# Two buffers for the low half of key and query tiles, and another order of the transfers beside them

## The edit

`qk_lo` gets a second buffer, used in turn. The semaphore that counted both stores becomes one for the high store and one for each low buffer. `qk_hi` is written when the high store of the tile before has landed and its `qk_lo` has been computed; `qk_lo` when the low store of two tiles before has landed. The stack loads wait for the two stores of their own tile as before. In the queue the order weight half 0, weight half 1, high store, low store becomes weight half 0, high store, low store, weight half 1.

```diff
-        qk_lo = sb("qk_lo", [P, L], FP32R)
+        qk_lo = sb("qk_lo", [P, 2, L], FP32R)
...
-            def load_weights(tile):
+            def load_weights(tile, part):
...
-                for part in range(2):
-                    sp.dma_start(w_tile[:, i % WS, part].bitcast(FP32), w_scratch[w, :, part]).then_inc(
-                        w_loaded[i % WS][part], FULL)
+                sp.dma_start(w_tile[:, i % WS, part].bitcast(FP32), w_scratch[w, :, part]).then_inc(
+                    w_loaded[i % WS][part], FULL)
...
                 sp.wait_ge(hi_out, i + 1)
-                sp.dma_start(kept[0], qk_hi[:, :].bitcast(FP32)).then_inc(halves_kept, FULL)
+                sp.dma_start(kept[0], qk_hi[:, :].bitcast(FP32)).then_inc(hi_kept, FULL)
                 sp.wait_ge(lo_out, i + 1)
-                sp.dma_start(kept[1], qk_lo[:, :].bitcast(FP32)).then_inc(halves_kept, FULL)
+                sp.dma_start(kept[1], qk_lo[:, i % 2].bitcast(FP32)).then_inc(
+                    lo_kept[i % 2], FULL)
...
-                sp.wait_ge(halves_kept, 2 * FULL * (PLAN.qk[kind, g // NG, g % NG] + 1))
+                i = PLAN.qk[kind, g // NG, g % NG]
+                sp.wait_ge(hi_kept, FULL * (i + 1))
+                sp.wait_ge(lo_kept[i % 2], FULL * (i // 2 + 1))
...
                 if tile and tile[0] in "QK":
-                    load_weights(tile)
+                    load_weights(tile, 0)
                 tile = PLAN.tile(y - 1)
                 if tile and tile[0] in "QK":
                     keep_halves(tile)
                     if PLAN.qk[tile] < 2:
                         stack(tile[0], 0)
+                tile = PLAN.tile(y + 1)
+                if tile and tile[0] in "QK":
+                    load_weights(tile, 1)
...
                     if i:
-                        act.wait_ge(halves_kept, 2 * FULL * i)
+                        act.wait_ge(hi_kept, FULL * i)
+                        act.wait_ge(lo_out, i)
...
                     dve.wait_ge(proj_done, PLAN.no[tile] + 1)
-                    dve.wait_ge(halves_kept, 2 * FULL * i)
+                    dve.wait_ge(hi_kept, FULL * i)
+                    dve.wait_ge(lo_out, i)
...
                 dve.wait_ge(hi_out, i + 1)
+                if i >= 2:
+                    dve.wait_ge(lo_kept[i % 2], FULL * (i // 2))
                 nc.vector.scalar_tensor_tensor(
-                    out=qk_lo[:, :], in0=bank(tile), scalar=b_, in1=qk_hi[:, :].bitcast(FP32),
+                    out=qk_lo[:, i % 2], in0=bank(tile), scalar=b_, in1=qk_hi[:, :].bitcast(FP32),
```

More of the change, by code:

```diff
@@ L254, in xattn_program @@
         max_loaded = [sem(f"max_loaded{n}") for n in range(SS)]
-        halves_kept, minus_ones = sem("halves_kept"), sem("minus_ones")
+        hi_kept = sem("hi_kept")
+        lo_kept = [sem(f"lo_kept{n}") for n in range(2)]
+        minus_ones = sem("minus_ones")
         q_stacked = [sem(f"q_stacked{n}") for n in range(SS)]
```

## The program it belongs to

```python
Q = split_heads(query @ Wq.T + bq)          # 16 x 512 x 512 inputs, 512 x 512 weights
K = split_heads(key @ Wk.T + bk)
V = split_heads(value @ Wv.T + bv)
scores = einsum('bhqd,bhkd->bhqk', Q, K) / sqrt(32)
attn = softmax(where(mask == 0, -1e9, scores))
ctx = einsum('bhqk,bhkd->bhqd', attn, V)
x = ctx @ Wo.T + bo + query
return layernorm(x) * ln_g + ln_b
```

## Baseline

| | before |
|---|---|
| median of three runs | 1682.52 us (1680.51 to 1682.59) |
| the profiled execution, its span | 1682.58 us, 1680.8 us |
| TensorE busy (span) | 1608.1 us, 96% |
| ScalarE, GpSimd, VectorE busy (span) | 80%, 84%, 70% |
| TensorE busy between 100 and 1550 us | 1427.22 of 1450 us, granted clock 1.00 |
| ScalarE busy between 624 and 634 us | 9.41 of 10.00 us |
| issue to landing, median: `qk_hi`, `qk_lo` stores, weight halves | 2.9, 3.7, 3.2 us |

### Its profile

How to read it: one execution, slowest core, us unless ns; L and a number is a source line. 1 busy time by engine, 2 the same in 40 slices (tenths; PEclk the granted TensorE clock), 3 DMA queues, 4 the chain that set the end, 5 groups by cost and what they waited for, 6 DMA issues and landing times.

```text
span 1680.8 us, 25568 instructions
## 1 busy us (share of the span) xinstructions
PE 1608.1 (96%) x7997; PEld 1029.3 (61%) x7997; DVE 1168.9 (70%) x2852; ACT 1349.6 (80%) x1555; POOL 1408.6 (84%) x875
## 2 busy tenths in 40 slices
PE   7879999999999999999999999999999999999986
PEld 5546666666666666666666666666666666665633
DVE  6647767767777676777767677676777767676744
ACT  3668888887889788788888878888888888878772
POOL 5558888898889989889898988989898997988683
PEclk9999999999999999999999999999999999999977
DMA  7886676776767677586777757667676867757401
GB/s 250 249 252 193 166 225 183 208 220 175 242 164 235 182 214 221 159 241 175 220 197 202 217 166 233 192 209 218 170 231 169 241 179 202 225 171 220 102 9 69
DMA packets 197479, 327.58 MB, mean 195 GB/s; under 512 B 39264, under 2 KB 39264, under 8 KB 197344
## 3 DMA queue, kind: packets, MB, share of 16 engines
q1 hardware_dynamic: 197344, 325.94, 66.5%
HBM read 236.72 MB, written 89.13 MB: 194 GB/s over the span
## 4 chain that ended last, share of the span: by engine, by line
PE 78%; DMA 12%; DVE 6%; POOL 2%; issue 1%; ACT 1%; SPq 0%; DVEq 0%; ACTq 0%; POOLq 0%
PE proj_bank L1099 37%; PE ring L973 12%; PE exp_banks L988 12%; PE ctx_bank L1004 12%; DMA stack_scratch<-qk_lo 11%; DVE qk_lo L817 2%; PE ring L1024 2%; DVE ring L776 2%; PE ring L1033 1%; DVE qk_hi L814 1%; DMA b_all<-ln_b_dram 1%; ACT qk_hi L663 1%; POOL total L497 1%; PE ctx_bank L1099 0%; POOL c_lo L475 0%
## 5 line engine op out<-in xcount | busy, mean ns | idle before, releaser
L776 DVE CUSTOM_DVE_ANT_0 ring<-ring,bias 128x512 f32<-128x512 f32 x1024 | 690.5, 711 | 308.0 <-PE ring L973 306.7
L643 ACT ACTIVATE probs<-exp_banks 128x1024 f32<-128x1024 f32 x512 | 524.5, 1025 | 226.2 <-PE exp_banks L988 223.9
L614 ACT CAST exp_banks<-biasT 128x1024 f32<-128x1024 bf16 x512 | 520.7, 1017 | 23.1
L973 PE MATMUL ring<-k_stack,q_stack 96*128 96x512 f32 x1024 | 333.3, 403 | 15.4 <-DVE maxes L776 10.9
L988 PE MATMUL exp_banks<-q_stack,k_stack 98*128 98x512 f32 x1024 | 327.6, 402 | 3.0 <-ACT exp_banks L614 3.0
L505 POOL TENSOR_TENSOR total<-total,probs 128x1024 f32<-128x1024 f32 x126 | 299.4, 2400 | 10.0 <-ACT probs L643 1.2
L497 POOL TENSOR_TENSOR total<-total,probs 128x2048 f32<-128x2048 f32 x63 | 290.4, 4609 | 11.5 <-ACT probs L643 2.9
L497 POOL TENSOR_TENSOR total<-probs 128x2048 f32<-128x2048 f32 x63 | 289.5, 4596 | 0.0
L1004 PE MATMUL ctx_bank<-probs,v 128*32 128x512 f32 x2048 | 278.5, 616 | 0.7 <-DVE recipT L843 0.7
L973 PEld LDWEIGHTS ring<-k_stack,q_stack 96*128 96x128 f32 x1024 | 194.8, 191 | 75.5 <-DVE maxes L776 25.0
L988 PEld LDWEIGHTS exp_banks<-q_stack,k_stack 98*128 98x128 f32 x1024 | 194.0, 191 | 58.5 <-issue 9.2
(11 more groups left out here) (131 smaller groups left out, 2248.8 us busy)
## 6 DMA issues: line engine op xcount, KB each, us to landing
w_tile<-w_scratch SPq DMA_DIRECT2D x240, 256.0 KB, 3.2
k_stack<-stack_scratch SPq DMA_DIRECT2D x192, 256.0 KB, 4.6
q_stack<-stack_scratch SPq DMA_DIRECT2D x192, 256.0 KB, 6.6
stack_scratch<-qk_hi SPq DMA_DIRECT2D x128, 256.0 KB, 2.9
stack_scratch<-qk_lo SPq DMA_DIRECT2D x128, 256.0 KB, 3.7
c_raw<-cT_dram SPq DMA_DIRECT2D x64, 256.0 KB, 3.7
x_raw<-xT_dram SPq DMA_DIRECT2D x64, 256.0 KB, 4.7
mask_raw<-mask_dram SPq DMA_DIRECT2D x64, 256.0 KB, 4.6
```

The source lines that it names most:

```text
L614: nc.scalar.copy(exp_banks[:, 2 - 2 * wave:4 - 2 * wave, :], biasT[:, kc:kc + 1, :].to_broadcast([P, 2, L])).then_inc(seeded, 1)
L643: nc.scalar.activation(probs[:, u % PS, 2 - 2 * wave:4 - 2 * wave, :], exp_banks[:, 2 - 2 * wave:4 - 2 * wave, :], ACT.Exp).then_inc(exps, 1)
L776: nc.vector.tensor_tensor_reduce(out=ring[:, n % 2], in0=ring[:, n % 2], in1=bias[:, c], scale=1.0, scalar=LOWEST, op0=ALU.subtract, op1=A ...
L973: nc.tensor.matmul(ring[:, n % 2], q_stack[0:3 * D, at, c * P:(c + 1) * P], k_stack[0:3 * D, at, :], start=True, stop=True).then_inc(ring_ ...
```

## On the chip

Run time went down by 1.2%.

The changed kernel takes 1663.09 us (median of five runs, 1662.57 to 1664.21), against 1682.52 us for the kernel before in the same comparison (1679.06 to 1685.25): a ratio of 0.9875, with a 95% interval of 0.9858 to 0.9891, or 19.4 us less.

A forecast was written before the change was run, and what follows sets the result against it. TensorE, busy 1427 of 1450 us in the steady stretch, was taken to bound the kernel; 18 to 19 of about 22 us idle before projections would go: 1682.5 - 18.5 = 1664 us, range 1658 to 1674 us.

The forecast's parts named there:

- The main cause: qk_hi waits until the low store of the tile before has landed (21.6 us VectorE, 17.2 us ScalarE), freeing TensorE's bank late.
- The size of the sum: Of about 22 us of TensorE's idle time before projections, 18 to 19 us were expected to go.
- The part of the order: In the queue, the high store has only one weight half ahead of it; no separate size given.
- The second buffer: With two low buffers qk_hi waits only for the high store, issued 1.19 us earlier, median landing 2.9 against 3.7 us.
- ScalarE as what gives some back: Between 624 and 634 us ScalarE, busy 9.41 of 10.00 us, can't follow a faster TensorE without lagging; evacuations may come later.
- The danger: Later weight halves arrive late: 0.5 us on each of 75 tiles, less the gain, about 1700 us; chance of slower 0.03.

## Afterwards

### Why the prediction was right

Forecast were 1664 us and a range of 1658 to 1674 us; measured were 1663.09 us, a ratio of 0.9875 (0.9858 to 0.9891) to the kernel before.

**The main cause holds.** In the kernel before, one semaphore counted the stores of both halves, so the next `qk_hi` waited for the low store, which was issued 0.9 us after the high one on average (1.19 us in the tile that the prediction read): 38.8 us of waits on VectorE and ScalarE, passed on to TensorE as 22.0 us of idle time before projections. Over these 34 waits it landed 1.25 us after the high one on average. Waiting for the high store instead is what brings most of the time: with that alone (old order of transfers, one low buffer) the kernel took 1669.45 us where the kernel before took 1683.97 us on the same chip, 14.5 us less. The waits of TensorE for `qk_lo` fell from 22.0 to 7.2 us there, and to 3.9 us in the whole change; of the 38.8 us of waits on the other two engines 12.5 us were left, for the high store. The Trainium skill, "Perfetto Trace Analysis", section "Identifying Performance Opportunities", says that a gap which repeats on the engine that should be saturated can mean too few buffers. The trace agrees that there was such a gap (some 1.5 us in each of 15 sequences), but what closed most of it was a finer semaphore.

**The size of the sum holds.** 18 to 19 of 22 us were to come. TensorE's wait for `qk_lo` fell by 22.0 - 3.9 = 18.1 us, and the median by 19.4 us. That it came out so close is partly luck: the reason given for the 3 to 4 us that were not to come was wrong (below), a second profile of the changed kernel has only 2.0 us of that wait left, and on another chip the gain of the same two kernels was 12.8 us (1674.33 to 1661.56 us, ratio 0.9895 to 0.9935). Why the kernel before is faster on that chip stays open.

**The part of the order was seen too large.** The prediction counted a shorter queue ahead of the high store (one weight half instead of two) as one of three reasons. The new order alone took 1680.87 us where the kernel before took 1683.97 us, a ratio of 0.999 (0.9972 to 1.0008). Most stores that are waited for (29 of 34 in the kernel before) come behind six loads of 256 KB each, which bring the halves back in stacked form for the score matmuls; with one weight half less ahead of the stores the waits were still 34.9 of 38.8 us. On top of the split semaphores the order gave some 3 us (1669.45 to 1666.34 us with one low buffer), with intervals that overlap.

**The second buffer carries little.** The prediction spoke of two low buffers and the shorter wait as one thing. Without the second buffer the change took 1665.13 us beside 1661.56 us with it, and 1669.45 us beside 1665.24 us in the old order. The difference of some 4 us is near the limit of these measurements (the intervals overlap both times), and `qk_lo` waited only 1.4 and 3.5 us for its single buffer, since it is written 0.78 us after `qk_hi`.

**The step that failed: ScalarE as what gives some back.** The prediction held that ScalarE, busy 9.41 of 10.00 us in the densest units (a unit is one of the 16 steps of a sequence), could not follow a faster TensorE without lagging, and put down to it the 3 to 4 us that were not to come. In the changed kernel it is busy 15.62 of 16.00 us there while TensorE is busy 16.00 of 16.00: it followed, with almost nothing to spare. Cutting its row normalisation to one column, 24 us of work, left its wait for the high store at 9.4 us (9.3 without the cut). What was left had another cause: once or twice in a sequence `qk_hi` waited for a high store issued behind those six loads, 12.5 us in all. With three of the six issued after the store, TensorE waits 0.2 us for `qk_lo` instead of 2.0 us (3.9 in the first profile) while ScalarE is as busy as before (1233.7 against 1231.2 us between 100 and 1550 us), and the kernel takes 1658.62 us beside 1661.56 us, with intervals that overlap. The Trainium skill, "DMA: Bandwidth & Descriptors", section "Queues, rings and completion order", says that each transfer engine takes descriptors up in the order of its ring. The trace agrees: all 18 high stores that were waited for in the changed kernel landed after the six loads issued ahead of them, 5.5 to 6.7 us after their issue, against 2.0 us for the quickest of all.

**The danger was named rightly.** Slower was to come from second weight halves that land late. None was late in the steady part of the changed kernel. Issued one unit (5.8 us) later still, 66 of them held TensorE for 118.2 us and the kernel took 1838.04 us.

### What to carry to other kernels

When an instruction waits on a count of several transfers, ask which of them it really needs: a semaphore for each gave 14.5 us here (1683.97 to 1669.45 us), before any buffer was added or any transfer moved. Price a store by the occasions on which somebody waits for it and by what stands ahead of it in the queue, not by its median landing: issuing both weight halves after the stores made the high store's median better (2.5 to 2.0 us) and ScalarE's wait for it longer (9.3 to 17.6 us), while issuing three of the loads of stacked halves after the stores ended that wait. Look at whether the engine said to be too busy really stops the one that bounds: a ScalarE that was 98% busy was still fast enough here. And where a view names no releaser, see whether a transfer landed just before: 3.2 us of waits for the high store stood there as "issue".

### What the runs showed of the hardware that was not expected

With the second weight half issued one unit later, the matmuls themselves became slower: TensorE was busy 1665.7 us with the same 7997 matmuls, against 1605.5 us. The granted clock between 100 and 1550 us was 0.97 on average. In that stretch it stood at 0.50 (1.2 GHz) for 81.9 us, in some twenty short pieces, and at 1.00 (2.4 GHz) for the rest; in the changed kernel it stood at 0.50 for 6.8 us there. TensorE had been waiting for weights 66 times, by 1.8 us on average and 3.8 us at most. So the waits cost more than their length: the profiled span grew by 180.6 us (1661.6 to 1842.2 us), of which 118.2 us are these waits and 60.2 us the longer busy time.

The kernel before differed more between chips (four medians of 1674.33 to 1683.97 us) than the changed kernel (two, 1661.56 and 1663.09 us). That fits a kernel that waits for stores, but it was not tested.
